# Causal attention: the mask added by VectorE in the maximum instead of by a matrix product

**Profile.** One profiled execution on the slowest core, in us unless ns is written; L12 is line 12 of the kernel. 1 busy time (PEld: TensorE's weight loads), 2 busy tenths in 40 slices (PEclk: granted clock), 3 DMA queues, 4 the chain that ended last, 5 costly groups with the idle time before them and its releaser, 6 DMA issues. The chain is left out here.

```text
span 2656.8 us, 42598 instructions
## 1 busy us (share of the span) xinstructions
PE 2344.6 (88%) x15672; PEld 1547.6 (58%) x15672; DVE 1434.5 (54%) x3277; ACT 1136.6 (43%) x1948; POOL 652.7 (25%) x852
## 2 busy tenths in 40 slices
PE   1489998999899999959999998889899799599996
PEld 1377754444436799934444434267665545489995
DVE  6825375785565222257888883666568456511114
ACT  6543334655433111135667665342343334234444
POOL 6110232222110033231101000200156410245551
PEclk8689977998998999978999999779999799699998
DMA  5200122220112199832112101022111110588896
GB/s 190 63 4 1 32 52 35 49 49 17 29 34 106 42 333 334 307 106 40 26 25 43 31 2 49 2 66 72 33 26 27 45 28 2 181 294 347 354 346 236
DMA packets 86594, 269.52 MB, mean 101 GB/s; under 512 B 25306, under 2 KB 44242, under 8 KB 70124
## 3 DMA queue, kind: packets, MB, share of 16 engines
q1 hardware_dynamic: 70708, 233.69, 28.3%
q0 software_dynamic: 15680, 33.12, 3.9%
HBM read 207.95 MB, written 23.94 MB: 87 GB/s over the span
## 5 line engine op out<-in xcount | busy, mean ns | idle before, releaser
L1534 DVE TENSOR_REDUCE cmax<-ring 128x1 f32<-128x512 f32 (+3 forms) x896 | 514.7, 625 | 141.6 <-PE ring L1404 78.5
L1519 ACT ACTIVATE prob<-st_ps 128x1024 f32<-128x1024 f32 x448 | 413.6, 932 | 243.6 <-PE st_ps L1396 241.0
L2980 PE MATMUL A<-xbT,w 128*128 128x128 f32 x2512 | 301.5, 276 | 0.3 <-issue 0.3
L2980 PEld LDWEIGHTS A<-xbT,w 128*128 128x128 f32 x2512 | 291.6, 193 | 0.6 <-issue 0.5
L1444 PE MATMUL acc<-prob,v 128*32 128x256 f32 (+2 forms) x3200 | 268.4, 410 | 1.2 <-POOL prob L1337 0.7
L3220 DVE COPY yb<-C 128x256 f32<-128x256 f32 x118 | 50.0, 424 | 284.1 <-PE C L2988 284.1
L2897 POOL DMA_INDIRECT y_rows_dram<-yb,dst x118 | 116.4, 986 | 323.8 <-DVE yb L3220 320.6
L2988 PE MATMUL C<-w,hid 128*128 128x256 f32 x632 | 149.5, 380 | 0.0
L1396 PE MATMUL st_ps<-qst,kst 64*128 64x512 f32 (+3 forms) x560 | 139.9, 497 | 9.1 <-DMA qst<-crow 7.8
L1404 PE MATMUL ring<-kst,qst 48*128 48x512 f32 (+3 forms) x560 | 131.1, 404 | 9.9 <-DVE cmax L1534 6.6
L2884 POOL DMA_INDIRECT xb<-x_rows_dram,src x118 | 115.0, 975 | 99.4 <-DVE src L3190 64.1
(11 more groups left out here) (462 smaller groups left out, 4501.6 us busy)
## 6 DMA issues: line engine op xcount, KB each, us to landing
w<-L3f_W_dram SPq DMA_DIRECT2D x79, 1026.0 KB, 8.4
w<-L1f_W_dram SPq DMA_DIRECT2D x39, 1536.0 KB, 8.9
room<-y_rows_dram SPq DMA_DIRECT2D x8, 1024.0 KB, 9.2
kst<-parts SPq DMA_DIRECT2D x120, 64.0 KB, 2.4
qst<-parts SPq DMA_DIRECT2D x120, 64.0 KB, 2.4
gate<-L2f_gates_dram SPq DMA_DIRECT2D x5, 1536.0 KB, 7.1
first<-parts SPq DMA_DIRECT2D x96, 64.0 KB, 2.4
qT<-dense SPq DMA_DIRECT2D x84, 64.0 KB, 2.4
```

The source lines that it names most:

```text
L1519: act.activation(prob[:, step % PROBS, 2 * p:2 * p + 2, 0:n], st_ps[:, p, :, 0:n], ACT.Exp, scale=scale)\
L1534: dve.tensor_reduce(cmax[:, a, t:t + 1, k0 // CH], spot(key)[:, 0:k1 - k0], AX.X, ALU.max)\
L2980: mm = pe.matmul(A[:, j % 2 * 2 + a, f * TB:(f + 1) * TB], up_w(w[:, j % WB], a, k, f), xbT[:, j % 2, k, :], start=(k == 0), stop=(k == KT ...
```

**Old kernel.**

| | before |
|---|---|
| median of 3 runs | 2654.47 us |
| profiled execution, its own time | 2658.48 us |
| its span | 2656.8 us |
| TensorE busy | 2344.6 us (88%) |
| TensorE's weight loads busy | 1547.6 us (58%) |
| VectorE busy | 1434.5 us (54%) |
| ScalarE busy | 1136.6 us (43%) |
| GpSimd busy | 652.7 us (25%) |

**Computes.**

```python
q = split_heads(x @ Wq + bq)
k = split_heads(x @ Wk + bk)
v = split_heads(x @ Wv + bv)
scores = jnp.einsum('bhqd,bhkd->bhqk', q, k) / math.sqrt(hd)
causal = jnp.tril(jnp.ones((s, s), dtype=bool))
scores = jnp.where(causal[None, None], scores, jnp.asarray(-10000.0, scores.dtype))
probs = jax.nn.softmax(scores, axis=-1)
ctx = jnp.einsum('bhqk,bhkd->bhqd', probs, v)
```

**Patch.** The mask tile grows from 128 to 512 columns: its last 128 are the causal mask as before, the columns ahead of them are zero. The score product of a piece on the diagonal is no longer followed by a mask product. VectorE reads that piece with one instruction that adds the last 128, 256, 384 or 512 columns of the wide mask, writes the sum to a new tile `masked` that nothing reads, and takes the maximum. Pieces without a mask keep the plain maximum. Other stages that use the 128-column mask read the last 128 columns of the wide one.

```diff
-            pool.affine_select(out=env.causal_qk[:, :], in_=env.causal_qk[:, :], compare_op=ALU.is_ge, fill=MASKED,
-                               base=0, pattern=[[-1, P]], channel_multiplier=1).then_inc(s.shaped, 1)
+            pool.affine_select(out=env.causal_wide[:, :], in_=env.causal_wide[:, :], compare_op=ALU.is_ge, fill=MASKED,
+                               base=CH - P, pattern=[[-1, CH]], channel_multiplier=1).then_inc(s.shaped, 1)
...
+            masked = sbuf(nc, inner, "masked", [P, HU, CH], BF16) if kind == "causal" else None
...
-                        masked = kind == "causal" and k1 == (t + 1) * P
...
-                        mm = pe.matmul(spot(key)[:, 0:k1 - k0], stack_of(0, gm)[rows, 1 - p, t * P:(t + 1) * P],
-                                       stack_of(1, gm)[rows, 1 - p, k0:k1], start=True, stop=(not masked), skip_group_check=True)
-                        if not masked:
-                            mm.then_inc(s.dve_filled, 1)
-                    for side in range(2 if chunk and masked else 0):
-                        to = spot(("piece", c, 2 * (1 - p) + side))
-                        pe.matmul(to[:, k1 - k0 - P:k1 - k0], env.identb[:, :], env.causal_qk[:, :], start=False, stop=True,
-                                  skip_group_check=True).then_inc(s.dve_filled, 1)
+                        pe.matmul(spot(key)[:, 0:k1 - k0], stack_of(0, gm)[rows, 1 - p, t * P:(t + 1) * P],
+                                  stack_of(1, gm)[rows, 1 - p, k0:k1], start=True, stop=True, skip_group_check=True).then_inc(s.dve_filled, 1)
...
-                        dve.tensor_reduce(cmax[:, a, t:t + 1, k0 // CH], spot(key)[:, 0:k1 - k0], AX.X, ALU.max)\
-                           .then_inc(s.dve_freed, 1)
+                        if kind == "causal" and k1 == (t + 1) * P:
+                            dve.tensor_tensor_reduce(out=masked[:, a, 0:k1 - k0], in0=spot(key)[:, 0:k1 - k0], in1=env.causal_wide[:, CH - (k1 - k0):],
+                                                     scale=1.0, scalar=-3e38, op0=ALU.add, op1=ALU.max,
+                                                     accum_out=cmax[:, a, t:t + 1, k0 // CH]).then_inc(s.dve_freed, 1)
+                        else:
+                            dve.tensor_reduce(cmax[:, a, t:t + 1, k0 // CH], spot(key)[:, 0:k1 - k0], AX.X, ALU.max)\
+                               .then_inc(s.dve_freed, 1)
...
+        env.causal_qk = env.causal_wide[:, CH - P:]
```

More of the change, by code:

```diff
@@ L102, in _ @@
         def _(pool):
-            tiles = (env.ident, env.identb, env.causal_qk, env.causal_kq, env.window_qk, env.window_kq)
+            tiles = (env.ident, env.identb, env.causal_wide, env.causal_kq, env.window_qk, env.window_kq)
             for t in tiles:
@@ L3285, in decoder @@
             eps=sbuf(nc, st, "eps", [P, 1]), ones=sbuf(nc, st, "ones", [P, P]), after=sbuf(nc, st, "after", [P, P]),
-            causal_qk=sbuf(nc, st, "causal_qk", [P, P], BF16), causal_kq=sbuf(nc, st, "causal_kq", [P, P], BF16),
+            causal_wide=sbuf(nc, st, "causal_wide", [P, CH], BF16), causal_kq=sbuf(nc, st, "causal_kq", [P, P], BF16),
             window_qk=sbuf(nc, st, "window_qk", [P, WINQ], BF16), window_kq=sbuf(nc, st, "window_kq", [P, WINQ], BF16))
+        env.causal_qk = env.causal_wide[:, CH - P:]
         env.w3 = env.wide[:, 0:3 * KT * D].rearrange("p (a k n) -> p a k n", a=3, k=KT)
```

**Estimate beforehand.** The prediction took TensorE to bound the causal attention, the only part where the change acts. From 2654.5 us it took off 20 us for the mask products and added 6 us for VectorE: 2640 us, range 2618 to 2660 us.

**Outcome.** The edit saved 0.77% of the run time.

The changed kernel takes 2638.2 us (median of 11 runs, 2628.55 to 2647.56), the kernel before, timed beside it, 2658.72 us (11 runs, 2652.93 to 2664.45). The ratio is 0.9923 (95% interval 0.9906 to 0.994): 20.5 us less. The profiled execution of the changed kernel took 2628.6 us (span 2626.7 us), one of its fastest runs, so the two profiles differ by 30.1 us, more than the medians do.

A forecast was written before the change was run, and what follows sets the result against it.

The forecast's parts named there:

- a gain of 20 us on TensorE: Causal attention: removing the 256 mask products was taken to save 20 us, from readings of 15 and 36 us.
- the 6 us given back for VectorE: Causal attention: 6 us added back to the time, because VectorE holds ring banks that TensorE waits for.
- the place of the products: Causal attention: VectorE no longer has to wait for the mask products; named, with no time of its own in the sum.
- That TensorE bounds the stage: Causal attention, about 330 to 645 us: TensorE busy 141.38 of the first 150 and 158.92 of the next 165 us.
- What a pair of mask products takes: Causal attention, TensorE: a pair displaces 0.12 us at one place, busy time says 0.28 us; 128 pairs give 15 and 36 us.
- What VectorE's instruction costs: 256 maxima with a second operand: mask streaming should be free; about 60 ns each allowed, 15 us of VectorE time.
- That VectorE's banks would give some back: Causal attention: VectorE at about 237 of 295 us, 80%, holds ring banks that TensorE waits for; 6 us given back.
- The way to the other side: Causal attention: fused instruction costs two passes, VectorE needs 346 of 315 us, kernel near 2685 us; slower by over 0.3%: 0.14.

**Why the prediction was right.**

Forecast were 2640 us within 2618 to 2660 us, by a gain of 20 us on TensorE less 6 us for VectorE. Measured were 2638.2 us, with a ratio to the kernel before of 0.9923 (0.9906 to 0.994), 20.5 us less. That the time lies within 2 us of the forecast is in part luck: the forecast's gain of 14.5 us was 6 us too small, and the kernel before, timed beside the changed one, took 2658.7 us where the forecast started from 2654.5 us. The direction and the mechanism were right; off were the 6 us given back for VectorE and the place of the products, which was put at nothing.

**The main cause: TensorE, which sets the pace of the causal stage, no longer makes 256 mask products.** That is shown by putting them back: with the mask products restored beside VectorE's fused instruction, the kernel took 2656.3 us, a ratio of 1.0001 (0.9988 to 1.0013), and the whole gain was gone. In the traces the causal stage fell from 330.05 to 307.39 us. By the stages, 14.6 of these 22.7 us are TensorE's time and 8 us the place of the products between a result and its reader; the split is rough (last paragraph of this section).

**That TensorE bounds the stage** was right: it was busy for 311.6 of 330.05 us before and 285.0 of 307.39 us after.

**What a pair of mask products takes** was bounded rightly, and from the right view; that the 20 us taken is so near the whole gain is partly luck. The busy time of 0.28 us a pair overlaps with its neighbours; by the starts of the products around it a pair held up TensorE by 0.12 us where a projection followed, and by 0.24 us where the product with the values followed. The forecast had looked at one place with 0.12 us and at the busy time, and took 20 us for all 128 pairs, between 15 and 36 us. Summed over the stage from each start to the next, the mask products held 30.5 us, once a wait for a transfer that only happened to stand behind one of them is taken out, and 9.4 us came back behind the score products. In the first 79 us of the stage, which end with that wait, little was gained at all (78.88 us before, 76.82 us after, with 56 of the products in it); the clock there was lower after, 0.75 against 0.81, so the wait and the clock are not separated.

**What VectorE's instruction costs** was too large in the forecast, and it is the term that was off. 60 ns each and 15 us of VectorE time were allowed, with 6 us of it on the path. The trace shows 82 ns for a separate read of the accumulator, 21.1 us in all, but the read lies over the end of its own instruction and the start of the next: VectorE's busy time in the stage was 224.65 us before and 223.99 us after. In the kernel with both, the fused instruction and the mask products, the reads cost at most 3.5 us. Without any mask in the maximum the kernel was not faster than the changed one: 2643.3 us, 0.9947 (0.9929 to 0.9965). So nothing of the 6 us is seen as a cost of the new instruction.

**That VectorE's banks would give some back** was half right. The weight loads waited 37.9 us for banks that VectorE frees, against 26.1 us before. But this is not because of the new instruction: with the plain maximum for all pieces and no mask they waited 38.4 us. TensorE, with fewer products, arrives earlier at the banks. Cutting the maxima to 128 columns, which takes VectorE from 224 to 126 us in the stage, moved the changed kernel no further than the intervals (0.9904, 0.9885 to 0.9923): waits for ScalarE grew from 29.6 to 37.8 us, waits for the transfers of the maxima from 10.9 to 18.9 us, and the granted clock of the stage was 0.86 instead of 0.88.

**The way to the other side**, a fused instruction of two passes, did not come: it takes 687 ns over 512 columns, the plain maximum 683 ns.

**What the forecast named but put at nothing** is that VectorE no longer waits for a mask product: the place of the product counted too. With the 256 products back on TensorE, but where no maximum waits for them, the kernel took 2645.7 us, 0.9953 (0.9936 to 0.997): its stage was 322.02 us, 14.6 us longer than in the changed kernel and still 8 us shorter than before. So part of the gain comes from VectorE's earlier start on a bank. How large it is, is known only roughly: 8 of 22.7 us by the stages of one trace each, 0.47 of 0.77% by the ratios, and 8.5 of 24.0 us when the runs of all kernels are set to the same granted clock of 0.915.

**What to carry to other kernels.**

Where TensorE sets the pace and VectorE reads the products anyway, a mask belongs into VectorE's reading instruction: the second operand cost 3 to 4 ns of some 400 to 700 here. Size a removed product by the starts of its neighbours in the timeline at several places, not by its busy time, and look at where it stood: a product between a result and its reader costs that reader's start as well, and one ahead of a wait for a transfer may be worth little. When times are added up from start to start, take such a wait out first: here one of 7 us stood behind a mask product before and behind a score product after, and looked like a gain and a loss. Once the leading engine is emptier, the next waits (banks, exponentials, the clock) take a share back, so further relief on VectorE bought little.

**What the runs showed of the hardware.**

The accumulator read of 82 ns lies over the end of its own VectorE instruction, which it outlasts by 8 ns (median), and over the start of the following one (both start at 525.63 us in the trace), so 256 of them left VectorE's busy time in the stage where it was: 224.65 us before, 223.99 us after.

TensorE's granted clock in the causal stage differed between kernels, in one profiled execution of each: 0.89 before and with the products moved, 0.88 after and with both the fused instruction and the mask products, 0.86 without a mask and with short maxima, 0.91 with short maxima and mask products. Over whole runs the median granted clock was 0.915 for the kernel before (22 runs), 0.912 for the changed one (11 runs) and 0.910 without any mask (10 runs). Within the changed kernel alone it ranged from 0.906 to 0.918, and with it the time: the run at 0.918 took 2628.55 us, those at 0.906 took 2647.56 and 2646.27 us. The three kernels without mask products had medians of 0.910 to 0.912, the four with them 0.913 to 0.917. That the kernels with less TensorE work got less of the full clock is what these runs show; why, they do not.
